# Edge softmax of a graph layer: another order of scans and weighing, the crossing row from a table, the factor matrix by ScalarE, the carried maximum without a copy

## The edit

- maxima_2 (the scans over tiles) runs behind the reduction of quad 0 and not ahead of the scores of quad 1; TensorE's maxima_up goes ahead of the second half of that quad's sums.
- maxima_3 (the scans over edges with the carried maximum) runs ahead of the scores of quad 1 and not behind them.
- In quad 1 the reduction of the scores runs last, behind maxima_4, the weighing and the rescaling.
- TensorE's subtract_maxima goes ahead of the second half of the sums, factors ahead of the second half of the queries' spreading.
- The copy of the carried maximum is left out: the scan writes 17 columns and makes the first one itself.
- The crossing row is made once for all batches at the start, stored, and loaded with each batch's tables (a third small load in place of VectorE's comparison).
- gd becomes an 8x8 matrix with very negative numbers off its diagonal, so that ScalarE's exponential gives the factor matrix gm directly; the "plus one where nothing crosses" is now the bias of the copy of psF.

```diff
@@ -92,7 +92,7 @@
-KB = 15
+KB = 12
 KACT = 3
@@ -105,6 +105,7 @@
     tab_dram = dram("tab_dram", (5, TILES))
+    cross_dram = dram("cross_dram", (NB, P))
     slots_dram = dram("slots_dram", (EXPERTS * CAPP, RW))
@@ -171,19 +172,22 @@
         res = sb("res", [P, 2, P + 1])
-        tabs = sb("tabs", [HEADS, 2, 5, T])
+        tabs = sb("tabs", [HEADS, 2, 4, T + 1])
         FR = sb("FR", [P, 2, P])
         F2 = sb("F2", [P, P])
         M = sb("M", [P, P])
         LB = sb("LB", [P, 2, T])
-        Lm = sb("Lm", [HEADS, 2, T])
+        Lm = sb("Lm", [HEADS, 2, T + 1])
         CC = sb("CC", [HEADS, 2, 36])
         tmpD = sb("tmpD", [P, 2, T])
         ccol = sb("ccol", [P, 2])
-        gd = sb("gd", [HEADS, 1])
-        gx = sb("gx", [HEADS, 1])
+        off8 = sb("off8", [HEADS, HEADS])
+        gd = sb("gd", [HEADS, HEADS])
         gm = sb("gm", [HEADS, HEADS])
-        crossOH = sb("crossOH", [HEADS, P])
+        crossOH = sb("crossOH", [HEADS, 2, P])
+        crossT = sb("crossT", [NB, P])
+        crsT = sb("crsT", [NB, 1])
+        uncrossed = sb("uncrossed", [P, NB])
         PP = sb("PP", [P, 2, T, HEADS, 2])
@@ -674,6 +678,8 @@
             sp.wait_ge(s["tabs_st"], 6 * 16)
+            sp.dma_start(crsT[:, :], tab_dram[4:5, 0:TILES:T].rearrange("a b -> b a"),
+                         allow_slow_non_contiguous=True).then_inc(s["crs_in"], 16)
@@ -727,11 +733,14 @@
                     sp.wait_ge(s["chain_B"], (an.g + 1) * KB)
+                    sp.wait_ge(s["fb_done"], an.g + 1)
                     sp.dma_start(res[:, an.r, :],
                                  res_dram[ds(an.B * T, T), :].unsqueeze(1).to_broadcast([T, HEADS, P + 1])
                                  ).then_inc(res_in[an.r], 16)
-                    sp.dma_start(tabs[:, an.r, :, :], tab_dram[:, ds(an.B * T, T)].unsqueeze(0)
-                                 .to_broadcast([HEADS, 5, T])).then_inc(res_in[an.r], 16)
+                    sp.dma_start(tabs[:, an.r, :, 1:], tab_dram[0:4, ds(an.B * T, T)].unsqueeze(0)
+                                 .to_broadcast([HEADS, 4, T])).then_inc(res_in[an.r], 16)
+                    sp.dma_start(crossOH[:, an.r, :], cross_dram[ds(an.B, 1), :].to_broadcast([HEADS, P])
+                                 ).then_inc(res_in[an.r], 16)
@@ -740,6 +749,9 @@
             rows_of(0, a["x"], 1)
+            sp.wait_ge(s["cross_ready"], 1)
+            sp.dma_start(cross_dram[:, :], crossT[:, :]).then_inc(s["cross_st"], 16)
+            sp.wait_ge(s["cross_st"], 16)
             with sp.Fori(0, LAYERS - 1) as l:
@@ -770,7 +782,7 @@
-            for name, n in (("q_ready", SB), ("g_used", 2 * RQ), ("v_used", RQ), ("chain_B", 2 * KB),
+            for name, n in (("q_ready", SB), ("g_used", 2 * RQ), ("v_used", RQ), ("chain_B", 2 * KB), ("fb_done", 2),
                             ("tr_done", 2 * EU), ("hT_done", 2),
@@ -939,8 +951,8 @@
                         return
-                    act.wait_ge(s["chain_B"], bn.g * KB + (12 + 2 * KB))
-                    act.activation(gx[:, :], gd[:, :], ACT.Exp, scale=SCALE).then_inc(s["act_B"], 1)
+                    act.wait_ge(s["chain_B"], bn.g * KB + (11 + 2 * KB))
+                    act.activation(gm[:, :], gd[:, :], ACT.Exp, scale=SCALE).then_inc(s["act_B"], 1)
@@ -952,8 +964,8 @@
                         return
-                    act.wait_ge(s["fb_done"], bn.g + 1)
-                    act.activation(fB[:, :], psF, ACT.Copy, bias=1.0).then_inc(s["act_B"], 1)
+                    act.wait_ge(s["fb_done"], bn.g + 3)
+                    act.activation(fB[:, :], psF, ACT.Identity, bias=uncrossed[:, ds(bn.B, 1)]).then_inc(s["act_B"], 1)
@@ -1121,14 +1133,14 @@
                         return
-                    pe.wait_ge(s["chain_B"], bn.g * KB + (7 + 2 * KB))
+                    pe.wait_ge(s["chain_B"], bn.g * KB + (6 + 2 * KB))
                     pe.matmul(psDn, selH[:, :], CC[:, bn.r, :].rearrange("a (b w) -> a b w", b=2)[:, :, 0:T],
                               start=True, stop=True).then_inc(s["max_down"], 1)
                 def subtract_maxima(bn):
                     if bn is None:
                         return
-                    pe.wait_ge(s["chain_B"], bn.g * KB + (11 + 2 * KB))
+                    pe.wait_ge(s["chain_B"], bn.g * KB + (10 + 2 * KB))
                     pe.matmul(psP, M[:, :], nident[:, :], start=True, stop=False)
@@ -1136,9 +1148,8 @@
                         return
-                    pe.wait_ge(s["chain_B"], bn.g * KB + (14 + 2 * KB))
                     pe.wait_ge(s["act_B"], bn.g * KACT + 2)
-                    pe.matmul(psF, crossOH[:, :], gm[:, :], start=True, stop=True).then_inc(s["fb_done"], 1)
+                    pe.matmul(psF, crossOH[:, bn.r, :], gm[:, :], start=True, stop=True).then_inc(s["fb_done"], 1)
@@ -1169,20 +1180,20 @@
                         clear_other(old, 0, banks)
-                        add_up(old, 1, banks)
+                        if i == 0:
+                            maxima_up(batch(-1))
                         if i == 1:
                             subtract_maxima(batch(-1))
+                        add_up(old, 1, banks)
                         expand_q(quad(i + 1), 0)
-                        if i == 0:
-                            maxima_up(batch(-1))
                         if i == QB - 1:
                             turn_scores(batch(0))
                         clear_other(old, 1, banks)
+                        if i == 1:
+                            factors(batch(-1))
                         expand_q(quad(i + 1), 1)
                         if i == 0:
                             maxima_down(batch(-1))
-                        if i == 1:
-                            factors(batch(-1))
@@ -1195,6 +1206,10 @@
             project(0)
+            pe.wait_ge(s["cross_ready"], 1)
+            pe.wait_ge(s["hT_done"], 2 * PAIRS + 2)
+            pe.transpose(psG[:, 0:NB], crossT[:, :], ident[0:NB, 0:NB]).then_inc(s["cross_t"], 1)
+            pe.wait_ge(s["cross_out"], 1)
             with pe.Fori(0, LAYERS - 1) as l:
@@ -1543,7 +1558,7 @@
                     cb.at(bn.g)
-                    dve.wait_ge(res_in[bn.r], (bn.use + 1) * 32)
+                    dve.wait_ge(res_in[bn.r], (bn.use + 1) * 48)
                     dve.wait_ge(s["at_done"], bn.g + 1)
@@ -1557,18 +1572,17 @@
                     dve.wait_ge(s["max_up"], bn.g + 1)
-                    cb.inc(dve.tensor_copy(here[:, 0:1], before))
-                    cb.link(dve.tensor_tensor(Lm[:, :, :], psUp[0:HEADS, :].rearrange("p (a t) -> p a t", a=2),
-                                              tabs[:, bn.r, 2:4, :], ALU.add))
-                    cb.inc(dve.tensor_tensor_scan(here[:, 1:T + 1], tabs[:, bn.r, 0, :], Lm[:, 0, :], before,
+                    cb.link(dve.tensor_tensor(Lm[:, :, 1:], psUp[0:HEADS, :].rearrange("p (a t) -> p a t", a=2),
+                                              tabs[:, bn.r, 2:4, 1:], ALU.add))
+                    cb.inc(dve.tensor_tensor_scan(here[:, 0:T + 1], tabs[:, bn.r, 0, :], Lm[:, 0, :], before,
                                                   ALU.add, ALU.max))
-                    cb.inc(dve.tensor_tensor_scan(here[:, 2 * T:T:-1], tabs[:, bn.r, 1, ::-1], Lm[:, 1, ::-1], -BIG,
+                    cb.inc(dve.tensor_tensor_scan(here[:, 2 * T:T:-1], tabs[:, bn.r, 1, :0:-1], Lm[:, 1, :0:-1], -BIG,
                                                   ALU.add, ALU.max))
                 def maxima_3(bn):
                     if bn is None:
                         return
-                    cb.at(bn.g, 7)
+                    cb.at(bn.g, 6)
                     dve.wait_ge(s["max_down"], bn.g + 1)
@@ -1576,17 +1590,13 @@
                                                    ALU.add, ALU.max))
-                    cb.inc(dve.tensor_tensor(gd[:, :], ccol[0:HEADS, 0:1], M[0:HEADS, 0:1], ALU.subtract))
+                    cb.inc(dve.tensor_scalar(gd[:, :], off8[:, :], ccol[0:HEADS, 0:1], M[0:HEADS, 0:1],
+                                             ALU.add, ALU.subtract))
                 def maxima_4(bn):
                     if bn is None:
                         return
-                    cb.at(bn.g, 12)
-                    cb.inc(dve.tensor_scalar(crossOH[:, :], iota_r[0:HEADS, :], tabs[:, bn.r, 4, 0:1], None,
-                                             ALU.is_equal))
-                    dve.wait_ge(s["act_B"], bn.g * KACT + 1)
-                    cb.inc(dve.scalar_tensor_tensor(gm[:, :], ident[0:HEADS, 0:HEADS], gx[:, 0:1],
-                                                    ident[0:HEADS, 0:HEADS], ALU.mult, ALU.subtract))
+                    cb.at(bn.g, 11)
                     dve.wait_ge(s["act_B"], bn.g * KACT + 2)
@@ -1616,17 +1626,19 @@
                 def body(quad, batch):
                     for i in range(QB):
                         if i == 1:
+                            maxima_3(batch(-1))
+                        scores(quad(i))
```

(19 more changed lines are left out.)

## The computation

```
kj = k[src] + e
vj = v[src] + e
alpha = einsum('ehd,ehd->eh', q[dst], kj) / sqrt(d)
m = segment_max(alpha, dst)
ex = exp(alpha - m[dst])
denom = segment_sum(ex, dst)
w = ex / (denom[dst] + EPS)
out = segment_sum(w[:, :, None] * vj, dst)
```

## Baseline

| what | value |
|---|---|
| time, median of 3 (lowest to highest) | 5134.03 us (5130.13 to 5135.43) |
| profiled execution: its time, its span | 5135.87 us, 5134.1 us |
| busy in the span: PE, DVE, ACT, POOL | 86%, 80%, 52%, 55% |
| mean granted TensorE clock | 0.954 of full speed |
| 1000 to 1400 us: busy us of PE, DVE, ACT, POOL | 368.60, 367.95, 257.53, 294.58 |
| 1000 to 1400 us: indirect DMAs, DMA share | 304, 0.82 |
| L1520 scores, DVE, mean of one | 1219 ns |
| L1535 reduction of a quad's scores, DVE | 1253 ns |
| L1560 copy of the carried maximum, DVE | 134 ns |
| L1585 crossing row, DVE | 278 ns |
| L1588 factor matrix, DVE | 213 ns |
| L1575, L1577 scans with the carried maximum, DVE | 480, 484 ns |

### Its profile

How to read it: one execution, slowest core, us unless ns; L and a number is a source line. 1 busy time by engine, 2 the same in 40 slices (tenths; PEclk the granted TensorE clock), 3 DMA queues, 4 the chain that set the end, 5 groups by cost and what they waited for, 6 DMA issues and landing times.

```text
span 5134.1 us, 107446 instructions
## 1 busy us (share of the span) xinstructions
PE 4439.8 (86%) x20495; PEld 3179.4 (62%) x20496; DVE 4095.6 (80%) x9797; ACT 2655.9 (52%) x7523; POOL 2812.5 (55%) x2932
## 2 busy tenths in 40 slices
PE   5979999999969899999999878899999999337998
PEld 3457767666744477676767644677677777224676
DVE  4569999999968699999999876799999999773344
ACT  0146666666633366666666523566666666452221
POOL 1157777777721377777777511777777777022111
PEclk9989999999989899999999989999999999657999
DMA  4468888888864588888888653888888888443221
GB/s 103 144 213 253 254 253 255 254 252 255 253 202 153 169 252 255 252 256 253 256 252 255 196 189 134 253 253 254 255 254 257 254 257 251 86 130 131 83 81 44
DMA packets 584586, 1079.09 MB, mean 210 GB/s; under 512 B 123639, under 2 KB 380467, under 8 KB 584496
## 3 DMA queue, kind: packets, MB, share of 16 engines
q0 software_dynamic: 241792, 788.38, 49.1%
q1 hardware_dynamic: 317856, 272.91, 17.7%
q10 hardware_dynamic: 24848, 16.88, 1.4%
HBM read 957.81 MB, written 124.42 MB: 211 GB/s over the span
## 4 chain that ended last, share of the span: by engine, by line
PE 30%; issue 24%; POOL 18%; DVE 17%; DMA 6%; DVEq 2%; ACT 1%; ACTq 1%; POOLq 0%; SPq 0%
POOL s_ring L828 18%; PE psQ L1076 11%; DVE s_W L1600 6%; PE psA L1160 5%; DMA s_ring<-kv_dram,s_idxb 4%; PE psQ L596 4%; PE psQ L1104 3%; PE psA L610 2%; PE psT L610 2%; DVE s_prod L1520 1%; PE psA L1076 1%; ACTq L877 1%; DVE s_prod L1526 1%; DVE s_M L1577 1%; DVE s_F L1575 1%
## 5 line engine op out<-in xcount | busy, mean ns | idle before, releaser
L828 POOL DMA_INDIRECT s_ring<-kv_dram,s_idxb x2640 | 2569.7, 973 | 930.1 <-issue 846.7
L1160 PE MATMUL psA<-s_W,s_G 128*128 128x272 f32 x5280 | 1419.7, 409 | 117.1 <-DVE psA L1613 110.4
L1104 PE MATMUL psQ<-s_qring,s_OH 128*128 128x264 f32 x5280 | 1426.8, 403 | 72.3 <-DVE s_prod L1526 46.2
L1160 PEld LDWEIGHTS psA<-s_W,s_G 128*128 128x128 f32 x5280 | 904.4, 191 | 350.3 <-issue 159.8
L1104 PEld LDWEIGHTS psQ<-s_qring,s_OH 128*128 128x128 f32 x5280 | 941.2, 193 | 285.3 <-issue 100.6
L1520 DVE TENSOR_TENSOR s_prod<-psQ,s_ring 128x1024 f32<-128x1024 f32 x660 | 804.7, 1219 | 261.6 <-DMA s_ring<-kv_dram,s_idxb 109.8
L1600 DVE TENSOR_TENSOR s_W<-s_ring,s_PP 128x256 f32<-128x256 f32 x2640 | 947.3, 421 | 33.9 <-PE psA L1160 11.9
L921 ACT ACTIVATE s_G<-s_iota_r,s_ndl 128x128 f32<-128x128 f32 x2640 | 866.3, 391 | 10.5 <-PE psA L1084 10.4
L1535 DVE TENSOR_REDUCE s_alpha<-s_prod 128x32 f32<-128x1056 f32 x660 | 827.0, 1253 | 23.5
L974 ACT ACTIVATE s_acc<-psA x1320 | 517.0, 392 | 547.2 <-PE psA L1147 526.0
L936 ACT ACTIVATE s_OH<-psG 128x512 f32<-128x512 f32 x660 | 394.5, 598 | 619.6 <-PE psG L1093 619.5
(11 more groups left out here) (258 smaller groups left out, 4269.8 us busy)
## 6 DMA issues: line engine op xcount, KB each, us to landing
s_qring<-qx_dram SPq DMA_DIRECT2D x1320, 132.0 KB
s_ring<-kv_dram,s_idxb POOLq DMA_INDIRECT x2640, 3.7
qx_dram<-s_ring POOLq DMA_DIRECT2D x75, 521.0 KB, 4.3
kv_dram<-s_ring POOLq DMA_DIRECT2D x75, 512.0 KB, 3.2
s_G<-qx_dram SPq DMA_DIRECT2D x75, 257.0 KB, 2.9
s_ring<-slots_dram SPq DMA_DIRECT2D x8, 2056.0 KB, 8.7
s_res<-res_dram SPq DMA_DIRECT2D x165, 64.5 KB
slots_dram<-s_zt ACTq DMA_DIRECT2D x8, 1032.0 KB, 15.0
```

The lines of the kernel that those rows point to most:

```text
L828: pool.indirect_dma_start(kv[:, an.r, t, :], None, kv_dram, bass.IndirectOffsetOnAxis(ap=idxb[:, an.r, t:t + 1], axis=0)).then_inc(kv_in[a ...
L1104: last = pe.matmul(psQ[:, j, 0:QW], OH[:, j, :], qring[:, 2 * x.i + h, :], start=True, stop=True)
L1160: last = pe.matmul(here, G[:, q.r, q.i * J + j, :], W[:, q.half, j, :, :].rearrange("p h w -> p (h w)"), start=False, stop=True, skip_grou ...
```

## On the chip

Run time went up by 0.54%.

The changed kernel takes 5161.01 us (median of 7 executions, 5157.63 to 5173.0), the kernel before beside it on the same chip 5135.19 us: ratio 1.0054, 95% interval 1.0042 to 1.0066. It is slower by half a per cent.

What follows compares the result with a forecast made beforehand. The prediction took GpSimd's indirect DMAs in the edge stage to bound the kernel: 5134 - 97 (wait removed) + 3 (set-up) = 5040 us, put at 5045 because a little of the wait may survive; range 5025 to 5105 us.

Steps and rivals of the forecast that it cites:

- GpSimd sets the pace, and its wait for the weighing of quad 1, 0.59 us per batch, vanishes: Edge stage: GpSimd's indirect DMAs set the pace; ending quad 1's weighing earlier removes waits above 0.30 us, 0.59 us on average.
- The batch becomes shorter by this wait, 97 us in all: Edge stage: the GpSimd wait of 0.59 us on average, removed over 165 batches, saves 97 us.
- The reduction of quad 1's scores can be moved behind the weighing at no cost, as GpSimd gets its slots 1.25 us earlier: VectorE, quad 1: the weighing must end 0.5 us earlier; moving the reduction behind it alone gives 1.25 us.
- TensorE's waits shrink: TensorE: idle time before the carried-maxima matmul (24.5 us in 37 batches) and sums awaiting the rescaling (24.8 us) both shrink.
- The removed VectorE work adds nothing by itself: VectorE: removing copy, crossing row and factor matrix (0.13, 0.28, 0.21 us) counts only as it frees GpSimd; not added again.
- The set-up adds about 3 us: Set-up: one more store and a transpose cost about 3 us once.
- The strongest way to a slower time: TensorE stalls at subtract_maxima, 0.3 us per batch, 5184 us: TensorE: late quad 1 scans stall subtract_maxima before the sums, each batch grows 0.3 us, 5184 us; chance of slower 0.06.

## Looking back

### Why the prediction was wrong

The main cause of the slower time is the new order of work, and not the parts taken from VectorE: with the old order kept, those parts alone brought the kernel to 5126 us, ratio 0.9981 to the kernel before. The new order took away one wait of GpSimd and TensorE's wait ahead of the carried-maxima matmul, and put two new limits of about the same height in their place: an indirect DMA that is held up on GpSimd in nearly every batch (the long DMA below), and a wait of VectorE for ScalarE's exponentials. A batch takes 21.3 us with both (it was 21.05 us before) and no less with either alone (21.4 us with the long DMA, 21.5 us with the wait for the exponentials), so taking one away brings nothing, and only both together free the gain. With the reduction of quad 1's scores back in its old place alone the kernel took 5180 us (ratio 1.0079), with one wait added behind the second short scan of maxima_2 alone 5183 us (1.0090), with both 5088 us (0.9894), against 5161 us (1.0054) for the change and 5135 to 5143 us for the kernel before beside them.

TensorE's part of the new order raises the first limit. With the reduction back and TensorE's subtract_maxima and factors in their old places too, the kernel took 5143 us (ratio 1.0005) in place of 5180: a DMA was then held up in 12 of 19 batches, in six of them for 0.4 us only. Why TensorE's order changes the hold-up, and how the 0.7% divides between it and the longer way to the exponentials, stays open.

Point by point:

- *GpSimd sets the pace, and its wait for the weighing of quad 1, 0.59 us per batch, vanishes.* Its idle time did fall, by 0.62 us per batch, but not because ring slots came back earlier. In the kernel with one wait behind the second short scan, which keeps the rest of the new order and has no long DMA, GpSimd's idle time is 6.15 us per batch (114.2 us in 18.6), more than the 5.56 us before the change. As far as these traces show, the wait went because the long DMA brought GpSimd to that place later; the added wait of 0.18 us on VectorE is too short to be the whole of the idle time that came back.
- *The batch becomes shorter by this wait, 97 us in all.* This is the step that failed first. It took the busy time of GpSimd as fixed, at 1.25 us from DMA to DMA (already before, 15.57 us per batch were more than the 15.2 us of 16 DMAs of 0.95). In the changed kernel one indirect DMA in nearly every batch lasts 1.62 to 2.22 us where the others take 0.95; GpSimd's busy time rose by 0.81 us per batch, more than the idle time that went. The long DMA runs beside the weighing of the quad-0 iteration and always ends 0.82 us behind it. Where the long DMA was left in and the wait for the exponentials taken away, the chain of waits ran over GpSimd and its gathers (29.3% and 13.6% of it), and the kernel took 5180 us.
- *The reduction of quad 1's scores can be moved behind the weighing at no cost, as GpSimd gets its slots 1.25 us earlier.* Failed as well. In the kernel before, the exponentials arrived while VectorE reduced (the scan's end at 1222.28, exponentials from 1223.42, the reduction from 1222.69 to 1223.94): the reduction covered the way over TensorE and ScalarE. Moved away, it left VectorE standing for 1.22 us per batch (23.1 us in 19). The way had also grown, from 1.2 to 2.4 us on average: to 1.9 us where only VectorE's scans and TensorE's maxima_up were moved, and by the rest where TensorE's subtract_maxima also stood ahead of sums for which ScalarE waits before it makes the exponentials. The slots did not come 1.25 us earlier, as nearly all of the moved 1.25 us became a wait. I had looked at what the moved instruction delayed, not at what it hid.
- *TensorE's waits shrink.* Right for the carried-maxima matmul (24.5 to 0.0 us between 700 and 1600 us) and, by less, for the sums behind the rescaling (24.8 to 20.0 us). But the spreading of queries now waits 14.3 us for VectorE's edge term, 6.2 us before: quad 2's scores start behind the moved reduction.
- *The removed VectorE work adds nothing by itself.* Nearly right: with the old order kept and only the copy, the crossing row and the factor matrix changed, the kernel took 5126 us, ratio 0.9981 (0.9971 to 0.9990).
- *The set-up adds about 3 us.* No run showed this term when it was set. The first gather starts 2.1 us later in the changed kernel (300.54 us, before 298.42).
- *The strongest way to a slower time: TensorE stalls at subtract_maxima, 0.3 us per batch, 5184 us.* The stall came, 0.28 us per batch (10.2 us in 37) on the weight load, but it alone does not make the kernel slow: it is the same in the kernel with both limits off (5.5 us in 20 batches), the fastest of all. That TensorE's new places do cost beside the long DMA is shown by the 5180 and 5143 us above. The two limits of the measured outcome were not among the ways that the prediction named.

With both limits off, a batch takes 20.8 us (400 us hold 308 DMAs), 0.27 us less than before, and not the 0.6 us of the forecast: GpSimd still waits once in nearly every batch of that kernel, with 0.49 to 1.70 us of idle time in place of 0.30 (19 times between 1000 and 1400 us). The likeliest number, 5045 us, would have been 40 us too low even for it.

What stays open is why this weighing holds a DMA up. The other weighings have the same four multiplications and the same operands' places and hold no DMA up by more than 0.22 us beyond its 0.95 in the changed kernel. The long DMA came with the early maxima_2 in each kernel that had it without a further wait on VectorE (also with a reduction between the scans and the weighing, or the scores behind it), and went with a wait right ahead of the weighing or between its multiplications; that it needs VectorE to run on unbroken is argued from this, not shown. The Trainium skill, page "SBUF — State Buffer", section "SBUF: two separate sides", says that a VectorE operation with two SBUF inputs and a GpSimd operation that reads SBUF contend for a shared pair of ports, and that whichever starts first has it for the whole instruction while the other is blocked. That a DMA beside such multiplications ends 0.82 us after the last of them agrees with this in part. That the hold-up lasts over all four, and that the same multiplications let DMAs through in the other quads, does not follow from it, and whether an indirect DMA reads SBUF there no run shows.

### What to carry to other kernels

Before an instruction is moved away, look at which result arrives while it runs: the zero in the idle column of the instruction behind it may be its work, and it turns into a wait as soon as it leaves. Where three engines are each busy or issuing for about 90% of a batch or more (here between 1000 and 1400 us TensorE 92%, VectorE 92%, and GpSimd 96% with the 0.30 us behind each DMA), a wait taken from one is worth only the distance to the next limit; undo the parts of such a change in pairs too, since here each fix alone made it slower (5180 and 5183 us) and both together took 1.1% off the kernel before. And count an engine's busy time as something that the order of another engine can change: compare the means of the instructions, not only the idle times.

### What the runs showed of the hardware

- An indirect DMA on GpSimd that takes 0.95 us elsewhere took up to 2.28 us beside four of VectorE's multiplications (2.28 us with the reduction put back, 2.22 us in the changed kernel), and its record shows the time as busy, not as idle. One semaphore wait ahead of these multiplications in the changed kernel took all of it away: the mean of one fell from 1024 to 964 ns. The Trainium skill, page "Perfetto Trace Analysis", section "GPSIMD Engine Instruction", advises to time GpSimd's instructions from start to start and not by their span; here both agree, since the next start moved with the end (1213.19 behind 1210.96).
- A memset of 0.34 us between two indirect DMAs put the second off by 0.18 us only; of the 0.30 us of idle time between them 0.16 us were left.
- One semaphore wait more in each batch on VectorE, with the long DMA gone by it, went with a kernel 22 us slower. The weighing started 0.18 us after the scan that it waited for, where it had started before the scan's end, and the chain of waits passes through both; that this is the whole of the 22 us was not tested.
